# Unread matrix products around a latent attention and a router, and a new order of its TensorE work

**Profile.** The page is one execution under the profiler, slowest core; times in us unless marked ns, Lnnn a source line. Parts: engine busy times, 40 slices in busy tenths (PEclk is TensorE's granted clock), DMA queues, the critical chain, the costliest instruction groups (busy, mean ns, idle before and its releaser), DMA issues. The chain is left out here.

```text
span 734.3 us, 15749 instructions
## 1 busy us (share of the span) xinstructions
PE 657.0 (89%) x6372; PEld 408.0 (56%) x6372; DVE 475.6 (65%) x816; ACT 384.7 (52%) x540; POOL 75.7 (10%) x129
## 2 busy tenths in 40 slices
PE   6969996999999999999999999996989886299993
PEld 4644553454555555555555555444576555299992
DVE  4737995986999999999999997004533756110001
ACT  2332332347777776777767777980175651032320
POOL 2181191000000000000000000002410000200002
PEclk9988999898999999999999999997886998599997
DMA  6695698436334442334334400003950000664502
GB/s 219 160 260 127 187 231 239 115 87 158 81 73 77 96 92 56 87 88 97 75 69 89 85 4 2 2 2 90 350 174 2 1 1 1 207 239 150 185 22 72
DMA packets 55171, 79.86 MB, mean 109 GB/s; under 512 B 8440, under 2 KB 38648, under 8 KB 55096
## 3 DMA queue, kind: packets, MB, share of 16 engines
q1 hardware_dynamic: 50880, 70.04, 34.8%
q0 software_dynamic: 4224, 8.85, 5.2%
HBM read 61.57 MB, written 17.30 MB: 107 GB/s over the span
## 5 line engine op out<-in xcount | busy, mean ns | idle before, releaser
L435 DVE TENSOR_REDUCE wq<-bank 128x1 f32<-128x512 f32 x464 | 289.6, 683 | 22.1 <-PE bank L564 21.4
L389 ACT ACTIVATE probs<-score_a 128x1024 f32<-128x1024 f32 x128 | 131.1, 1025 | 74.6 <-PE score_a L668 74.3
L676 PE MATMUL bank<-probs,values 128*17 128x256 f32 x2048 | 136.6, 384 | 0.0
L389 ACT ACTIVATE probs<-score_b 128x1024 f32<-128x1024 f32 x128 | 130.3, 1018 | 1.1 <-PE score_b L668 1.1
L564 PE MATMUL bank<-kst,qst 64*128 64x512 bf16 x336 | 98.8, 390 | 8.5 <-DMA kst<-k_parts 6.5
L676 PEld LDWEIGHTS bank<-probs,values 128*17 128x17 f32 x2048 | 47.7, 97 | 53.9 <-issue 28.1
L668 PE MATMUL score_b<-qst,kst 64*128 64x256 bf16 (+1 forms) x768 | 74.7, 271 | 0.5
L607 PE MATMUL bank<-probs,wk 128*128 128x512 f32 x128 | 65.6, 646 | 5.7 <-DMA bk<-in_L_xattn_bk 5.7
L668 PE MATMUL score_a<-qst,kst 34*128 34x256 bf16 (+1 forms) x768 | 60.8, 273 | 3.6 <-ACT probs L389 1.8
L618 PE MATMUL score_a<-wv,probs 128*128 128x256 f32 x256 | 61.6, 387 | 0.0
L1460 ACT ACTIVATE hT<-h_bank,b 128x128 f32<-128x128 f32 x88 | 23.9, 383 | 70.7 <-PE h_bank L1520 70.7
(11 more groups left out here) (199 smaller groups left out, 753.7 us busy)
## 6 DMA issues: line engine op xcount, KB each, us to landing
w<-in_L_ffn_W SPq DMA_DIRECT2D x19, 1024.0 KB, 6.4
k_parts<-parts SPq DMA_DIRECT2D x32, 384.0 KB, 4.8
kst<-k_parts SPq DMA_DIRECT2D x48, 192.0 KB, 3.3
probs<-in_ctx SPq DMA_DIRECT2D x16, 512.0 KB, 5.1
kst<-k_parts SPq DMA_DIRECT2D x48, 128.0 KB, 3.7
kst<-k_parts POOLq DMA_DIRECT2D x16, 192.0 KB, 6.0
kst<-k_parts SPq DMA_DIRECT2D x48, 64.0 KB, 3.5
kst<-k_parts POOLq DMA_DIRECT2D x16, 128.0 KB, 7.1
```

The lines of the kernel that those rows point to most:

```text
L389: act.activation(probs[r][:].rearrange("p h n -> p (h n)"), scores[u % 2], ACT.Exp).then_inc(s_ex, 1)
L435: v.reduce_max(maxes[:, k, c:c + 1], job_bank(job), AXX).then_inc(s_jd, 1)
L676: mm = pe.matmul(acc[32 * j:32 * j + D + 1, :], values[:, i // GROUPS * UNITS + u, i % GROUPS * HG + j, :], probs[u % len(probs)][:, j, :] ...
```

**Timings so far.**

| what | us |
|---|---|
| median of 3 runs (lowest, highest) | 728.73 (726.24, 735.28) |
| the profiled execution, its time | 735.99 |
| its span | 734.3 |
| TensorE busy in the span | 657.0 (89%) |
| TensorE's wait for the normalised rows of the latent attention (L878) | 3.83 |
| TensorE's wait for the slot rows read back (L1503) | 12.70 |
| bf16 products of 128x128, four of them, at full / half clock (L1137, from start to next start) | 0.32 / 0.54 |

**Reference program.**

```python
x = x + cross_attention(layernorm(x), ctx_1024)      # 16 heads over 4096 keys
x = x + latent_attention(layernorm(x))
x = x + expert_layer(layernorm(x))                   # router, top 1 of 8 experts

def latent_attention(x):
    kv_c = x @ W_kv
    kv_c = kv_c * rsqrt(mean(kv_c * kv_c) + EPS) * g_kv
    q_c = x @ W_q
    q = concat(heads(q_c @ W_qdec), rope(heads(q_c @ W_qrope)))
    k = concat(heads(kv_c @ W_kdec), rope(heads(x @ W_krope)))
    v = heads(kv_c @ W_vdec)
    attn = softmax(causal(q @ k.T * scale))          # 16 heads
    return (attn @ v) @ W_o

def expert_layer(x):
    probs = softmax(x @ router_W + router_b)
    gates = one_hot(argmax(probs)) * probs
    h = relu(x @ W1[e] + b1[e]); y = h @ W2[e] + b2[e]
    return sum_e gates[e] * y[e]
```

**Change tried.** A helper issues n products of the bf16 identity with itself, 128 by 512, into a PSUM bank; nobody reads them. It is called at eleven places on TensorE, 59 products in all: around the output product of the cross attention (5 and 8), at four places of the latent attention's projections and first units (8, 4, 6, 5), at its end (5), and in the router (5, 3, 7, 3); ahead of the 7 stands a new wait for the scatter. In the loop over units the order on TensorE becomes scores of u+2, transposes of u, values of u-1.

```diff
+def keep_busy(pe, t, bank, n):
+
+    for _ in range(n):
+        pe.matmul(bank.rearrange("p (a n) -> p a n", n=P), t["identb"][:, :], t["identb"][:, :].unsqueeze(1).to_broadcast([P, 4, P]),
+                  start=True, stop=True)
...
             mm.then_inc(s_ot, 1)
 
+            spare = score_a[:, 0:2, :].rearrange("p a n -> p (a n)")
+            keep_busy(pe, t, spare, 5)
             pe.wait_ge(s_otc, KT)
...
                 mm.then_inc(s_y, 1)
+            keep_busy(pe, t, banks[0][:, :], 8)
...
+            keep_busy(pe, t, vbank[0], 8)
             pe.wait_ge(s_xn, TT)
...
+            keep_busy(pe, t, abank[0], 4)
             pe.wait_ge(s_vr, KT)
...
             pe.wait_ge(s_vr, nv[0])
+            keep_busy(pe, t, pairs[0][:, 0, :], 6)
             pe.wait_ge(s_ar, na[0])
...
             unit_scores(0)
             unit_scores(1)
-            unit_transposes(0)
+            keep_busy(pe, t, pairs[2][:, 0, :], 5)
             for u in range(NU):
                 if u + 2 < NU:
                     unit_scores(u + 2)
-                if u + 1 < NU:
-                    unit_transposes(u + 1)
+                unit_transposes(u)
                 if u >= 2 and u % 2 == 1:
                     spread_sums(u // 2 - 1)
-                unit_values(u)
+                if u >= 1:
+                    unit_values(u - 1)
                 if u == NU - 2:
 
                     project_rows(0)
+            unit_values(NU - 1)
             spread_sums(NU // 2 - 1)
             for i in range(1, TT):
                 project_rows(i)
+            keep_busy(pe, t, pairs[2][:, 0, :], 5)
...
         @block.tensor
         def _(pe):
+            spare = hp[0][:, 0:4, :].rearrange("p f n -> p (f n)")
+            keep_busy(pe, t, spare, 5)
             for i in range(TT):
...
+            keep_busy(pe, t, spare, 3)
             pe.wait_ge(s_xts, KT)
...
+            pe.wait_ge(s_sc, 16 * TT)
+            keep_busy(pe, t, spare, 7)
             pe.wait_ge(s_xs[0], 16)
             pe.wait_ge(s_te, 1)
             transpose_rows(range(FIRST_TILES // 2))
+            keep_busy(pe, t, spare, 3)
             pe.wait_ge(s_st_c, FIRST_TILES // 2)
```

**Estimate beforehand.** TensorE was taken to sit on nearly all the chains of short steps, at half clock for much of the time. Terms: 5 + 9.7 + 1.5 - 0.6 + 1.8 + 1 = 18.4 us, so 710 us, range 703 to 721.

**Outcome.** Run time went down by 2.7%.

With the change the kernel takes 711.20 us (median of 4 runs, 709.36 to 713.21), against 729.75 us (726.24 to 735.28) for the kernel before: a ratio of 0.973, 95% interval 0.968 to 0.978. The profiled execution took 713.21 us, with a span of 711.5.

A forecast was written before the change was run, and what follows sets the result against it.

The forecast's parts named there:

- the ring of the loop: Loop over units: scores, maxima, exponentials, copy, transposes, values and next scores; two units take 6.53 us, with one wait of 0.99.
- The front: Front of the latent attention: products fill a 3.8 us wait and keep the clock full, a gain of 5 us.
- the query product: Front of the latent attention: 3.78 us at granted clock 0.50 should become about 1.9 at full clock.
- the latent product: Front of the latent attention, after the query product: should lose about as much time as that one.
- the output projection and the rotary products: Before and after the query and latent products: should lose some 1.5 us together.
- The loop: Loop over 16 units: TensorE's own 5.5 us per two units sets the pace; seven pairs at 5.7 gain 9.7 us.
- Five products ahead of the first transposes: Ahead of the loop's first transposes: unread products that cost 0.6 us.
- The last projections: Projections at the end of the latent attention, after the loop: a gain of 1.5 us.
- The logits: Router: the logits product took 3.59 us at half clock, a gain of 1.8 us.
- the first expert tile: Router: 6.46 us against 3.57; ten products ahead cost up to 1, the clock rises earlier, net gain 1 us.
- The way to a slower time: Clock stays at half, products stand ahead of waits already over, about 10 us for 20: 738 us; slower by over 2%: 0.05.

**Why the prediction was right in sum, and where its terms were off.**

The prediction was 710 us, range 703 to 721; measured were 711.20.

**The main cause: a full clock and a shorter ring, of about the same size.** The unread products keep TensorE's clock up, and the new order of scores, transposes and values takes a wait out of the loop. With the new order alone the kernel takes 722.09 us, with the unread products alone 720.83, with both 711.20, beside 729.75 and 733.96 us for the kernel before in the two series. So with the products there, the order is worth 9.6 us, and with the order there, the products 10.9. Between the profiles, the order alone takes 13.0 us off the stretch from the first scores to the end of the last projections, the products alone 4.3, and both together 14.3. Against another profile of the kernel before, of 731.17 us, whose clock in that stretch was 0.95 and not 0.85, the three are 10.1, 1.3 and 11.4, and nothing overlaps. So the overlap hangs on how long the kernel before was at the low clock in the run compared, and the ring of the loop gives way only to the order. Outside the loop the gain is the products': with the order alone, front and router took 49.43 and 21.16 us, as before.

**The front, forecast at 5 us.** The claim was that TensorE ran there at half clock after a wait of 3.8 us, that the products fill this wait, and that the query product falls to 1.9 us. It took 1.98 at a granted clock of 1.00, and the front fell from 49.32 to 43.51 us: a gain of 5.81. From start to start the query product gave 1.76 us of it and the latent product 1.57; the output projection and the rotary products, forecast at 1.5 together, gave 1.29 and 1.15. In another profile of the kernel before the clock fell after a wait of 3.70 us too but was low for a shorter time, and the front took 46.29 us, so against that run the gain is 2.78. The Trainium skill's page "TensorE: Matmul & The Clock Gate", section "What's actually happening", says that the clock has two states, 1.2 and 2.4 GHz, by how busy the array has been of late, and that the time at the lower one varies between runs of one kernel. The traces agree: the kernel before shows windows of 3 us at 0.50 and at 1.00 there, and the mean granted clock of its front was 0.86 in two profiles and 0.93 in a third.

**The loop, forecast at 9.7 us by a pace of 5.7 us for two units.** The mechanism was right: a ring of transposes, values, scores, maxima, exponentials and copy held two units at 6.53 us with one wait of 0.99 in it. With the products alone, at full clock, two units still took 6.53 us and TensorE's waits for the copies of probabilities rose to 9.9 us from 7.6; with the new order, in which the transposes of a unit come a turn later behind its scores, they took 5.34 us, and two such waits, of 0.4 and 0.3 us, were left. The term was too small: seven pairs took 580.04 - 543.02 = 37.0 us against 49.7, a gain of 12.6. The mis-sized number is the pace, which left 0.2 us for hand-offs that did not come and stood on 5.5 us of TensorE's own work, where 5.34 were measured. Five products ahead of the first transposes, forecast to cost 0.6 us, cost 0.5: from the first scores to the transposes of unit 1 it was 6.96 us (543.02 - 536.06) against 6.43.

**The last projections, forecast at 1.5 us.** From the last unit's transposes to their end it was 13.89 us before (613.23 - 599.34) and 11.69 after (591.73 - 580.04), a gain of 2.2. It could have been 3.9: in the profiled run of the change TensorE waited 1.32 us for VectorE's copy of the last units' output, a wait without products in it, the clock fell to 0.63 in a window of 3 us, and the last 24 projections took 7.03 us. In two other profiles with the same loop and the same products around it the wait was the same, and they took 5.36 at full clock.

**The logits, forecast at 1.8 us.** The product fell from 3.59 to 1.97 us, a gain of 1.6, and the stretch from the last projections to the end of the scatter from 20.96 to 19.00, by 1.96. This holds.

**The step that failed: the first expert tile, forecast as a net gain of 1 us.** The ten products around the transposes of the first slot rows did bring the clock back for the first tile, 3.73 us instead of 6.46. But the next step needs the second read of slot rows, 1152 KB, and this landed 9.7 to 10.5 us after the scatter in the seven profiles with the reads in their old order, with the ten products and without them. In the profiled run of the change it landed at 10.5: TensorE waited 1.84 us for it, the clock fell again (0.56 from 622 to 625 us), and the stretch up to the second tile's product grew from 13.91 to 14.36 us. In the profile with all products and the old order of the loop it landed at 9.7, the wait was 0.87 us, the clock stayed at 1.00 behind it, and the stretch took 12.82 us. So the forecast gain came in one profile of two, and the medians do not show it: with these ten products taken out the first tile was back at 6.45 us, the stretch took 13.97 and the kernel 710.84 us, the same time as the 711.20 of the whole change. The prediction took the tile's rate as the limit there and didn't ask when its next input lands. What holds this input back was shown too: with its read issued ahead of the second expert's weights it landed 6.1 us after its issue instead of 8.9, the stretch took 11.20 us and the kernel 707.62. What the ten products are worth with the reads in that order was not run. The Trainium skill's page "DMA: Bandwidth & Descriptors", section "Queues, rings and completion order", says that each DMA engine takes the descriptors of one queue's ring in order; the landings of 8.9 us behind the weights and 6.1 ahead of them agree with that.

**The way to a slower time**, forecast at 738 us if the clock stays at half and the products stand ahead of waits that are already over, did not come. The four ahead of the query product cost nothing: it starts 2.03 us after the transposes ahead of it with and without them.

**Why the sum came out.** The terms add up to 18.4 us and the medians differ by 18.55, but this is partly luck. Between the two profiles that the terms were read from and compared with, the stages with the change gain 21.4 us, for the loop gave some 3 us more than forecast, the front 0.8 and the projections 0.7 more, the first expert tile lost 0.45 where 1 was to be gained, and the profiled run of before was longer than its median by 6.2 us (735.99 - 729.75). Against the profile of the 731.17 us run, front and loop gain 2.78 + 11.35 instead of 5.81 + 14.31. How the runs of the kernel before divide between more and less time at the low clock was seen in three profiles only and stays open beyond them.

**What to carry to other kernels.**

When an engine's waits in a loop are short but come once a turn, follow the ring that closes them through all engines, and move the step that can run a turn later; a higher clock alone leaves the ring's other engines where they are. Unread products paid here where they stood inside a wait and TensorE's rate was what ended next. Before filling a wait ahead of a transfer, look up when the input after it lands: here the queue order of two reads was worth 3 us with the ten products in place, and the ten products with the old queue order nothing that the medians show.

**What was not expected of the hardware.**

With the new order alone, TensorE's clock fell to half at about 543 us and was full again by 555 us, with the engine busy through 5.00 of 5.00 us in each window from 545 us on; the kernel before, in the loop, showed 0.50 from 550 to 560 us while also busy through 5.00 of 5.00 us, in a profile of 735.99 us. And a wait of 1.32 us was followed by a drop of the clock to 0.63 in the profile of the whole change, while in two profiles with the same loop and the same products around it the same wait left it at 1.00.
